# Adding two groups of an attention kernel together by DMA ahead of one projection

### What does this kernel compute?

```python
xn = layernorm(x)                                    # x: 4 x 4096 x 2048
qkv = einsum('nlck,cki->nlci', xn as 32 heads of 64, Wqkv) + bqkv
scores = einsum('nlcd,nled->nldce', q, k) / 8        # per token and feature d: 32 x 32 heads
attn = softmax(scores, axis=-1)                      # over e
ctx = einsum('nldcm,nlcd->nldm', attn, v).transpose(0, 1, 3, 2)   # summed over c
s = einsum('nlck,ko->nlco', ctx, Wout) + bout
g = silu(down(silu(gate(xn)) * up(xn)))              # 2048 -> 8192 -> 2048, int8 weights with scales
y = x + s * g
```

### Which lines change?

Six rooms stay. Groups 2p and 2p+1 form a pair: after both have had their halves added, a third accumulating DMA (`add_groups`) adds the odd group's sum to the even one's, and `project` runs once per pair, accumulating four pairs. Even group 2p uses room p % 6, odd group 2p+1 room (p + 3) % 6. So an even group takes the room of the odd group five before it and waits for that pair's third add; an odd group takes the room of the even group seven before it and waits for that pair's projection.

```diff
+def room(t):
+    return t // 2 % 6 if t % 2 == 0 else (t // 2 + 3) % 6
...
             def scores(t):
...
-                if t >= 6:
-                    e.wait_ge(p_ctx, t - 5)
+                if t >= 6 and t % 2 == 0:
+                    e.wait_ge(d_pair[(t // 2 - 3) % 3], 16 * ((t // 2 - 3) // 3 + 1))
+                elif t >= 6:
+                    e.wait_ge(p_ctx, t // 2 - 2)
...
-            def project(t):
-                s, i = t // 8, t % 8
-                e.wait_ge(d_acc[t % 6], 16 * (t // 6 + 1))
+            def project(p):
+                s, i = p // 4, p % 4
+                e.wait_ge(d_pair[p % 3], 16 * (p // 3 + 1))
...
-                                     c4[:, h, 8 * g:8 * g + 8, :], start=(i == 0), stop=(i == 7),
+                                     c4[:, h, 8 * g:8 * g + 8, :], start=(i == 0), stop=(i == 3),
...
-                                if 0 <= t - 5 < NG:
-                                    project(t - 5)
+                                if t % 2 == 0 and 0 <= t - 6 < NG:
+                                    project((t - 6) // 2)
...
+            def add_groups(p):
+                a, b = room(2 * p) * 4096, room(2 * p + 1) * 4096
+                for t in (2 * p, 2 * p + 1):
+                    e.wait_ge(d_acc[t % 6], 16 * (t // 6 + 1))
+                e.dma_start(out=E_b[:, a:a + 2048], in_=E_b[:, b:b + 2048],
+                            accum_op=ALU.add).then_inc(d_pair[p % 3], 16)
...
+                for t in GROUPS_AT[max(u - 2, 0)]:
+                    if t % 2 == 0 and 0 <= t - 4 < NG:
+                        add_groups((t - 4) // 2)
                 for t in GROUPS_AT[u - 1]:
                     if 0 <= t - 3 < NG:
                         add_pair(t - 3)
```

More of the change, by code:

```diff
@@ L206, in build_program @@
         d_acc = [sem(f"d_acc{i}") for i in range(6)]
+        d_pair = [sem(f"d_pair{i}") for i in range(3)]
         d_sub = [sem(f"d_sub{i}") for i in range(2)]
@@ L365, in load_xfin @@
                 if n == 48:
-                    e.wait_ge(p_ctx, NG)
+                    e.wait_ge(p_ctx, NG // 2)
                 elif 4 <= n < 48:
@@ L520, in exp_group @@
             def exp_group(t):
-                ev = E_b[:, (t % 6) * 4096:(t % 6 + 1) * 4096]
+                ev = E_b[:, room(t) * 4096:(room(t) + 1) * 4096]
                 e.activation(ev, ev, AF.Exp)._wait_ge(v_msub, t + 1).then_inc(a_exp, 1)
@@ L529, in evict_s @@
                     e.activation(s_stage[:, o:o + 512], pb[4 + h][:, 0:512], AF.Identity,
-                                 bias=bout_c[:, :])._wait_ge(p_ctx, 8 * (s + 1)).then_inc(a_s, 1)
+                                 bias=bout_c[:, :])._wait_ge(p_ctx, 4 * (s + 1)).then_inc(a_s, 1)
             e.wait_ge(v_const, 3)
@@ L667, in scores @@
                 o = (s % 2) * 4096
-                ev = E_b[:, (t % 6) * 4096:(t % 6 + 1) * 4096].rearrange("p (i e n) -> p i e n", i=2, e=NE)
+                ev = E_b[:, room(t) * 4096:(room(t) + 1) * 4096].rearrange("p (i e n) -> p i e n", i=2, e=NE)
                 q4 = qkv[:, o + 2048 + i * 128:o + 2048 + (i + 1) * 128].rearrange(
@@ L686, in halve1 @@
             def halve1(t):
-                ev = E_b[:, (t % 6) * 4096:(t % 6 + 1) * 4096].rearrange("p (i f) -> p i f", i=2)
+                ev = E_b[:, room(t) * 4096:(room(t) + 1) * 4096].rearrange("p (i f) -> p i f", i=2)
                 l1 = zl1[:, :].rearrange("p (i f) -> p i f", i=2)
@@ L876, in sums @@
                 o.then_inc(p_z, 1)
-            def project(t):
-                s, i = t // 8, t % 8
-                e.wait_ge(d_acc[t % 6], 16 * (t // 6 + 1))
+            def project(p):
+                s, i = p // 4, p % 4
+                e.wait_ge(d_pair[p % 3], 16 * (p // 3 + 1))
                 if i == 0 and s:
                     e.wait_ge(a_s, 2 * s)
-                c4 = E_b[:, (t % 6) * 4096:(t % 6) * 4096 + 2048].rearrange("p (h j n) -> p h j n", j=16, h=2)
+                c4 = E_b[:, room(2 * p) * 4096:room(2 * p) * 4096 + 2048].rearrange("p (h j n) -> p h j n", j=16, h=2)
                 for g in (0, 1):
@@ L963, in add_pair @@
             def add_pair(t):
-                b = (t % 6) * 4096
+                b = room(t) * 4096
                 e.wait_ge(v_uE, t + 1)
```

### What does the profiler show before the change?

The page is one execution under the profiler, slowest core; times in us unless marked ns, Lnnn a source line. Parts: engine busy times, 40 slices in busy tenths (PEclk is TensorE's granted clock), DMA queues, the critical chain, the costliest instruction groups (busy, mean ns, idle before and its releaser), DMA issues.

```text
span 3097.7 us, 42399 instructions; the slowest of 8 cores (3057.6 to 3097.7 us)
## 1 busy us (share of the span) xinstructions
PE 2970.7 (96%) x14492; PEld 1319.3 (43%) x14784; DVE 2775.8 (90%) x3050; ACT 2398.2 (77%) x2971; POOL 430.5 (14%) x638
## 2 busy tenths in 40 slices
PE   6699999999999999999999999999999998998998
PEld 3244444444444444444444444444433443443444
DVE  5687999999999999999999999998988898999852
ACT  5699999999999999999988888865654455665533
POOL 1011110101010101010101011012211122221221
PEclk9899999999999999999999999999997899999999
DMA  9576885555545455455444444498898789889667
GB/s 276 169 250 212 242 234 132 134 132 157 142 132 134 116 154 149 123 135 129 125 116 124 109 123 104 124 285 229 250 286 237 207 255 313 248 245 302 198 196 248
DMA packets 242466, 579.12 MB, mean 187 GB/s; under 512 B 20176, under 2 KB 134864, under 8 KB 221264
## 3 DMA queue, kind: packets, MB, share of 16 engines
q0 software_dynamic: 91008, 391.70, 47.1%
q1 hardware_dynamic: 151248, 184.69, 18.8%
HBM read 231.87 MB, written 92.27 MB: 105 GB/s over the span
## 4 chain that ended last, share of the span: by engine, by line
PE 75%; DVE 9%; ACT 7%; issue 5%; DMA 4%; SPq 0%; DVEq 0%; ACTq 0%; POOLq 0%
PE pb L835 26%; PE pb L833 25%; PE pb L863 16%; PE pb L886 4%; DVE E_b L723 2%; PE pb L874 2%; DVE E_b L675 2%; DMA E_b<-E_b 2%; DVE zl L693 1%; PE pb L825 1%; ACT E_b L522 1%; DVE zl L701 1%; DMA wring<-wd_pk 1%; DMA qkv_d<-E_b 1%; ACT xn L448 1%
## 5 line engine op out<-in xcount | busy, mean ns | idle before, releaser
L835 PE MATMUL pb<-xn,wring 128*128 128x512 bf16 x4047 | 1536.1, 380 | 9.2 <-DVE xn L594 1.5
L833 PE MATMUL pb<-xn,wring 128*128 128x512 bf16 x3949 | 1499.1, 380 | 9.6 <-DMA wring<-wgu_pk 5.8
L522 ACT ACTIVATE E_b<-E_b 128x4096 bf16<-128x4096 bf16 x256 | 922.5, 3604 | 118.3 <-DVE E_b L684 118.2
L863 PE MATMUL pb<-xn,wring 128*128 128x512 bf16 x3202 | 746.9, 390 | 13.0 <-ACT sig L482 4.2
L675 DVE TENSOR_TENSOR E_b<-qkv 128x4096 bf16<-128x4096 bf16 x256 | 585.0, 2285 | 62.9 <-PE pb L886 62.9
L833 PEld LDWEIGHTS pb<-xn,wring 128*128 128x128 bf16 x4096 | 401.3, 98 | 468.8 <-issue 14.0
L835 PEld LDWEIGHTS pb<-xn,wring 128*128 128x128 bf16 x4096 | 401.4, 98 | 457.6 <-issue 2.5
L684 DVE TENSOR_TENSOR E_b<-E_b,smax 128x4096 bf16<-128x4096 bf16 x256 | 585.3, 2286 | 2.7
L723 DVE TENSOR_TENSOR E_b<-E_b,u_b 128x4096 bf16<-128x4096 bf16 x256 | 584.7, 2284 | 0.1
L863 PEld LDWEIGHTS pb<-xn,wring 128*128 128x128 bf16 x3280 | 325.1, 100 | 402.3 <-issue 86.3
L967 POOL DMA_DIRECT2D E_b<-E_b x256 | 227.5, 889 | 1152.7 <-DVE E_b L723 1074.6
(11 more groups left out here) (70 smaller groups left out, 2058.3 us busy)
## 6 DMA issues: line engine op xcount, KB each, us to landing
E_b<-E_b POOLq DMA_DIRECT2D x256, 512.0 KB, 5.9
wring<-wd_pk POOLq DMA_DIRECT2D x205, 512.0 KB, 6.3
wring<-wgu_pk POOLq DMA_DIRECT2D x100, 1024.0 KB, 5.4
fuse_d<-gs SPq DMA_DIRECT2D x256, 128.0 KB, 1.9
qkv<-qkv_d SPq DMA_DIRECT2D x32, 1024.0 KB, 7.1
xn<-fuse_d SPq DMA_DIRECT2D x16, 2048.0 KB, 12.1
xnb<-wd_pk POOLq DMA_DIRECT2D x51, 512.0 KB, 6.6
fin<-x_tm POOLq DMA_DIRECT2D x12, 1024.0 KB, 8.1
```

Of the source, the lines that this page charges most:

```text
L522: e.activation(ev, ev, AF.Exp)._wait_ge(v_msub, t + 1).then_inc(a_exp, 1)
L833: e.matmul(pb[2 * (u % 2)][:, 0:TT], wring[:, w + c * 128:w + (c + 1) * 128], rv, start=(c == 0), stop=(c == CH - 1))
L835: o = e.matmul(pb[2 * (u % 2) + 1][:, 0:TT], wring[:, w + (CH + c) * 128:w + (CH + c + 1) * 128], rv, start=(c == 0), stop=(c == CH - 1))
L863: o = e.matmul(pb[jj][:, 0:TT], room[:, mi * 128:(mi + 1) * 128], xn[:, q * 8192 + mi * TT:q * 8192 + (mi + 1) * TT], start=(q == 0 and mi ...
```

### How long did it take before?

| | |
|---|---|
| time, median of 3 | 3078.89 us |
| the profiled execution's own time | 3099.22 us |
| its span on the slowest core | 3097.7 us |
| busy: TensorE, VectorE, ScalarE, GpSimd | 2970.7, 2775.8, 2398.2, 430.5 us |
| 300 to 1000 us: TensorE, VectorE, DMA share | 693.78, 669.00 us, 0.60 |
| 1000 to 1500 us | 497.42, 481.94 us, 0.52 |
| 1500 to 2000 us | 497.37, 492.29 us, 0.46 |
| 2080 to 2400 us | 306.65, 286.27 us, 0.88 |
| 2400 to 2700 us | 288.08, 275.56 us, 0.88 |
| adds issued, 1500 to 2000 us; 2080 to 2900 us | 47; 71 |

### Did it help?

The kernel now needs 6.9% more time.

The changed kernel takes 3292.18 us (3287.03 to 3298.72, 4 runs) beside 3078.19 us before (4 runs): a ratio of 1.069, 95% interval 1.0674 to 1.0706, or 214 us more.

A forecast was written before the change was run, and what follows sets the result against it. TensorE and VectorE were taken to bound the kernel together, with DMA 88% busy late. Stalls of some 30 us (middle) and 50 us (late), of which 66 us were kept, gave 3145 us, range 3040 to 3235.

The forecast's parts named there:

- a chain of two issues and two landings: From an odd group's weighing to the even group's scores: 10.9 us in the middle, 14.1 us late, against 9.6 us.
- the net loss of a pair: VectorE's stall less its slack: roughly 0.4 us for each of 80 middle pairs, 1.5 us for each of 35 late.
- The length of a wait in the middle: VectorE stands still about 1.3 us a pair mid-kernel, in three pairs of four; the maxima fill the fourth.
- The slack late: Late in the kernel VectorE has about 2 us of slack a pair, to set against a stall of about 3.5 us.
- The number of late pairs: 35 pairs late in the kernel lose 1.5 us each, some 50 us.
- The strongest way to the other side: Adds land sooner than their medians when VectorE waits, the stall stays inside the slack: about 3025 us; chance of faster 0.22.
- The added traffic: Half as many adds again make late landings longer rather than shorter; no size given.
- TensorE's saving: Half the projections go, at most 81 us of TensorE's work; what it saves is then spent waiting.

### Why was the prediction right on the direction and wrong on the size?

The main cause: an odd group's room, and the pair's projection, wait for two accumulating DMAs in series where one sufficed before, and both VectorE and TensorE stand still for that same landing. The changed kernel took 3290 us; with the third add still issued, but into an idle tile where neither a projection nor the next even group waits for it, it took 3051 to 3059 us in five of six runs. The wait is worth some 235 us, the third add as traffic about 29 us (measured alone on the kernel before), and the halved projections give back 52 us (the changed kernel without the third add took 3024 us). 235 + 29 - 52 is 212, beside 214 us measured. The closing of this sum is a weak check, because each term is a difference of neighbouring runs; what it tests is that the third add costs the changed kernel (28 us) what it cost the kernel before (29 us).

The direction and the mechanism were right: the prediction said that the scores of an even group would stall behind a chain of two issues and two landings, about 10.9 us in the middle of the kernel against 9.6 us of VectorE's work. In one pair the trace of the changed kernel shows 10.2 us from the end of the weighing to the projection's start, and VectorE's wait for adds is 324.7 us in 92 waits, all 92 before even groups, none before odd ones.

The step that failed is the net loss of a pair, put at 0.4 us for each of 80 pairs in the middle and 1.5 us for each of 35 late, some 80 us in all, of which the forecast of 3145 us kept 66. Measured against core 6 of the kernel before, the first 155 groups lost 74 us, about 0.95 us a pair, and the last 100 lost 143 us, about 2.9 us a pair. Three terms were wrong:

- The length of a wait in the middle. The stall was taken as 1.3 us in three pairs of four, about 1.0 us a pair. Measured between 300 and 1500 us: 100.2 us for 106 scores, so 1.9 us a pair. The share of pairs was right (37 waits for 53 pairs); the length of a wait was 2.7 us and not 1.3. The chain behind these 37 waits, from the weighing's end to the scores, was 12.54 us on average and not 10.9: 0.77 us to the odd group's add, 6.06 us from there to the third add, 5.71 us from there to the scores. The prediction had 0.55, 5.45 and 4.9 us, with landings at their median. One pair with a slow landing, changed kernel, timeline; its weighing had ended at 1124.60:

```profile
1125.14 0.88 POOL L979 DMA_DIRECT2D E_b<-E_b  x1 [8.90 <-DVE E_b L734]
1135.88 0.87 POOL L987 DMA_DIRECT2D E_b<-E_b  x1 [9.86 <-DMA E_b<-E_b]
...
1140.54 2.29 DVE L686 TENSOR_TENSOR E_b<-qkv 128x4096 bf16<-128x4096 bf16 x1 [5.78 <-DMA E_b<-E_b]
```

  The odd group's add left after 0.54 us, but 10.7 us passed until the third add. Why some landings are so slow no run shows. GpSimd's order is the smaller part, as far as the timeline tells the two apart. Early in the kernel an add stood behind a weight load that waited for TensorE:

```profile
297.66 2.28 DVE L734 TENSOR_TENSOR E_b<-E_b,u_b 128x4096 bf16<-128x4096 bf16 x1
...
305.56 0.53 POOL L946 DMA_DIRECT2D wring<-wgu_pk  x1 [7.24 <-PE pb L846]
306.09 0.93 POOL L979 DMA_DIRECT2D E_b<-E_b  x1
```

  The weighing ended at 299.94, and the add left 6.1 us later, where the prediction counted 0.55. But only 4 of the 128 odd groups' adds left more than 2 us after their weighing, and among the 37 waits this is the only one; in four others of them the third add left straight behind a load that had waited for TensorE.
- The slack late. The stall itself was about as forecast: 119.4 us for 62 scores between 2200 and 3000 us, so 3.9 us a pair against 3.5. But 2 us of it were to vanish in VectorE's slack. From 2200 us on a group took 11.1 us on core 6 before and 12.9 us after, so a pair lost 3.5 us and only some 0.3 us vanished. The slack had been read on core 0, which had a lower granted clock there. The stretch from 2400 to 2700 us before, core 0 and core 6:

```profile
2400.00:2700.00 300.00, 288.08 (x1355) 125.36 (x1382) 275.56 (x271) 162.12 (x165) 63.61 (x100) 0.95 0.88 258
...
2400.00:2700.00 300.00, 288.93 (x1413) 127.98 (x1441) 288.58 (x297) 179.37 (x189) 64.91 (x103) 0.99 0.90 262
```

  VectorE was free for 24.4 us on core 0, at clock 0.95, but for 11.4 us on core 6, at 0.99: about 0.9 us a pair, by an estimate from that row, and not 2.
- The number of late pairs. The loss of a pair grows from the 155th group on, which leaves 50 pairs and not 35.

What the sum didn't hold at all is the second wait. It counted TensorE's projection as work saved, 81 us at most, said only that the saving would be spent waiting, and never asked when that projection's input would be there: 199.4 us of TensorE's time now go into waiting for it (23.7 us before), and in the pair at 1538 us the granted clock was 0.50 for 4.4 us after a wait of 4.1 us. The runs showed how the two waits combine. With TensorE's wait alone taken away, by a projection that reads a constant, the kernel took 3288 to 3293 us, so nothing came back; with the room's chain alone shortened to one landing it took 3248 us; with both, 3097 us. So the scores' stall alone is enough for the loss, as the prediction's theory said, but easing it alone gave back only 44 us. What the projection's wait would cost with no stall of the scores at all stays open.

The strongest way to the other side, adds that land sooner than their medians when VectorE waits, failed: the 24 late waits lasted 5.0 us on average and up to 15.33 us. The added traffic was named in the right direction only, without a price; alone on the kernel before it took 29 us.

TensorE's saving was real but smaller than the 81 us named as a bound: 52 us in the changed kernel without the third add, where VectorE was busy 2771.2 us of a 3022.2 us span.

### What carries over to other kernels?

When work is moved from an engine to a DMA, write down everything that waits for that DMA's landing, on each engine in its program's order, and compare the time from the producer's end with each of those deadlines; a saving on the consumer is worth nothing if the consumer stands in line before it has its input. Two DMAs in series cost two issues and two landings, and a sum of medians leaves out the slow landings: here it gave 10.9 us, and the chains that were waited for took 12.5 us on average. Read the slack that is to hide a stall on more than one core and beside the granted clock: between 2400 and 2700 us VectorE of core 0 was free for 24.4 us, that of core 6 for 11.4 us. If one event releases two engines, easing one of them shows little; ease both before judging.

### What did the runs show of the hardware?

An accumulating DMA of 512 KB within the on-chip memory took 4.5 us at 1533 and 1538 us, where the DMA share was 0.68 to 0.74, and in a late pair, issued at 2710.77 us, some 15 us from issue to release. The medians were 4.9 us between 300 and 1500 us (DMA share 0.66) and 6.4 us between 2200 and 3000 us (0.87). The Trainium skill, "DMA: Bandwidth & Descriptors" (section "Anatomy of one DMA — SWDGE (gpsimd) path"), fits one DMA as about 2.0 us plus its bytes at 436 GB/s; for 512 KB that is an estimate of 3.2 us, and two in series would have fitted in the 9.6 us between two scores. The trace's 4.55 and 4.50 us decide: with their issues they made 10.2 us and did not fit.

The 4.1 us for which TensorE waited for the add at 1538 us cost more than themselves: the granted clock was 0.50 in the next 4.4 us, and over 2200 to 3000 us it was 0.92 beside 0.98 on core 6 before the change.
